# Windowed attention on one core: one stacked score matmul per bank, with four row terms refilled from DRAM for each key chunk

## The chip, the cores and the metric

One core of a Trainium2 chip runs the whole program. The metric is the device time of the program in microseconds (us). TensorE (PE) multiplies, VectorE (DVE) reduces and copies, ScalarE (ACT) takes exponentials and copies, GpSimd (POOL) does some elementwise work, SyncE (SP) issues most transfers; ACT has a DMA queue of its own.

## What is computed

Two residual blocks follow each other, x = x + attention(group_norm(x)), on x of shape (8, 32, 32, 192) in float32. In each, 12 heads of 16 channels attend over the 1024 tokens of an image, with a relative term for the key's row and one for its column:

```python
q, k, v = split(gn(x) @ w_qkv + b_qkv)          # (8 * 12, 1024, 16) each
attn = q @ k.T * 16 ** -0.5                     # (96, 1024, 1024)
rel_h = einsum("bhwc,hkc->bhwk", q4, Rh)        # q4: q as (96, 32, 32, 16)
rel_w = einsum("bhwc,wkc->bhwk", q4, Rw)
attn = attn.reshape(96, 32, 32, 32, 32) + rel_h[..., :, None] + rel_w[..., None, :]
out = softmax(attn.reshape(96, 1024, 1024)) @ v
return out @ w_proj + b_proj
```

## The kernel before

**Groups, units, pieces.** Four heads of one image are a group: three groups an image, six a round of the loop (two images), 48 in eight rounds over both layers. For a group the main loop runs 32 units (`UNITS`), one for each key chunk c of 128 keys and head j (u = 4 c + j). A unit has three steps: two halves of 512 queries, and for j of 1 and 2 the product of the chunk before with V (`pv`). Between them stand pieces of other work (`BODY[s][u][step]`): for the next group the row maxima (`max`, 64 banks a group, from unit 4 on, and `turn`), V (`v`, `vt`); for the group after it q and k (`qk`, units 17 and 18) and the tables' relative terms (`rel`, units 24, 26, 28 and 30); for the group before it the normalisation (`norm`), and once an image the projection (`proj`), the image's transposes (`xt`) and group norm (`gn`). `round_pieces` writes this order out by fixed weights; every engine follows it. It is the same before and after the change.

**Scores.** One matmul has 128 rows to contract, and the scores need more: q and k are split in two float32r parts each, and the relative terms are carried by rows too (32 for the key's column, 32 for its row, each with a fine part), against rows of zeros and ones in the key stack. So `scores` (line 844) multiplies the key stack kk first with the query stack qa (coarse parts), then with qb (fine parts and, in row 32, the negative row maximum), both with 128 rows, 512 columns into one of three banks `ps_s`:

```python
for m, stack in enumerate((qa[p], qb[p])):
    last = nc.tensor.matmul(ps_s[n % BANKS][:], kk[p][:, j, P * c:P * c + P], stack[:, j, cols],
                            start=m == 0, stop=m == 1)
```

ACT takes the exponential of each bank into a ring of six units (line 498), and `exps` lets PE reuse the bank. `scores_for_max` (line 826) multiplies qa with kk for the row maxima of the next group, transposed, into one of the three banks `ps_m` that all pieces share; DVE reduces each (line 608). `rel_scores` (line 810) makes the relative terms; ACT rounds them into rel_a (line 459), DVE takes the rest into rel_b (line 603).

**Stacks.** qa, qb and kk are there twice (p), for this group and the next. SP fills them at the beginning of each group's units by `fill_stacks` (line 258): for each head six transfers into qa and kk (semaphore `ak_placed[j]`, for which PE waits at the first maximum bank of that head), then four into qb (`b_placed`, for which PE waits at a group's first score and POOL in `parts`, line 409). The rows of zeros and ones of kk are copied once, before the loop (line 297). `place_max` (line 277) puts each head's maxima into qb. DVE's `heads_of_qk` (line 583) and ACT's `rel_heads` (line 453) wait for `ak_placed` before they overwrite their sources. SP issues in the order of its program: `place_max` of the last head, `fill_stacks`, loads of weights, storing and loading of the image, `place_max` of the other heads. ACT issues three small transfers a group (lines 472 to 477). Before the loop the same pieces prepare group 0, and q, k and relative terms of group 1 (`FIRST`).

## Time and profile before

| | before |
|---|---|
| runs, median of 3 | 4287.64 us (4273.89 to 4289.26) |
| profiled execution | 4277.18 us |
| its span, first to last instruction | 4275.4 us |
| mean granted TensorE clock | 0.965 |
| DMA, moved | 234.72 MB |
| HBM read, written | 23.95 MB, 14.14 MB |

The profile tells one execution. Busy time counts an engine's instructions; PE's are pipelined, so that two in a row overlap, and PEld is the load of weights that runs beside them. "Idle before" is what an engine waited ahead of a group of instructions, and the arrow names what ended the wait. The clock is the share of full speed that TensorE was granted (two levels, 1.2 and 2.4 GHz).

### The profile page before, as it was taken

To read this page: it belongs to the slowest core of one execution; us is meant where nothing else is said; L and a number is where in the kernel's file an instruction comes from. 1 tells how busy PE (TensorE), PEld (TensorE's weight loads), DVE (VectorE), ACT (ScalarE), POOL (GpSimd) and SP (SyncE) were. 2 spreads that over 40 slices of the span, in tenths; PEclk is the share of its full clock that TensorE was granted. 3 is DMA by queue.
4 is the path that set the end of the run, shared out by engine and by line. 5 is a ranking of instruction groups with operands and counts; after the bars stand their busy time and mean duration, and the time that the engine had idled before them with its cause. 6 is when DMAs were issued, how large, how long until landed. Compare 5 with 4: busy or idle time off the path is not lost.

```text
span 4275.4 us, 81554 instructions
## 1 busy us (share of the span) xinstructions
PE 4117.0 (96%) x27603; PEld 2510.2 (59%) x27603; DVE 2786.4 (65%) x4762; ACT 2046.6 (48%) x3423; POOL 407.8 (10%) x192
## 2 busy tenths in 40 slices
PE   3999999999999999999999999999999999999998
PEld 1555655656656665656555666565656556656665
DVE  4766666666657666676666667666666666667665
ACT  0245454554545445454544555455454444545444
POOL 3010001000100010010000100010010001000100
PEclk6799999999999999999999999999999999999999
DMA  3212332133223322322232223212422232223222
GB/s 92 53 36 44 78 51 54 36 72 62 39 59 62 61 42 51 76 41 53 57 59 53 41 65 66 54 36 59 74 39 54 46 67 56 39 68 61 53 42 46
DMA packets 134189, 234.72 MB, mean 55 GB/s; under 512 B 45700, under 2 KB 86684, under 8 KB 133724
## 3 DMA queue, kind: packets, MB, share of 16 engines
q1 hardware_dynamic: 114320, 226.43, 26.8%
q10 hardware_dynamic: 19404, 2.41, 0.5%
q8 instruction: 253, 4.15, 0.4%
q14 instruction: 212, 1.74, 0.2%
HBM read 23.95 MB, written 14.14 MB: 9 GB/s over the span
## 4 chain that ended last, share of the span: by engine, by line
PE 90%; DVE 5%; DMA 2%; issue 1%; ACT 1%; SPq 0%; POOL 0%; ACTq 0%; DVEq 0%; POOLq 0%
PE ps_s L855 32%; PE ps_m L831 19%; PE ps_u L866 18%; PE ps_m L823 9%; PE ps_m L789 4%; DVE mx L608 3%; PE ps_m L885 2%; PE ps_m L798 2%; DMA rsum<-rec_b 1%; PE ps_m L838 1%; PE ps_m L871 1%; DVE rel_b L603 1%; PE ps_m L754 1%; ACT rel_a L459 1%; PE ps_m L778 1%
## 5 line engine op out<-in xcount | busy, mean ns | idle before, releaser
L498 ACT ACTIVATE probs<-ps_s 128x512 f32<-128x512 f32 x3072 | 1793.1, 598 | 1611.8 <-PE ps_s L855 1035.4
L608 DVE TENSOR_REDUCE mx<-ps_m 128x1 f32<-128x512 f32 x3136 | 2043.8, 685 | 312.9 <-PE ps_m L831 300.8
L831 PE MATMUL ps_m<-kk,qa 128*128 128x512 f32 x3136 | 1350.2, 444 | 26.0 <-DVE rel_b L603 19.9
L855 PE MATMUL ps_s<-qa,kk 128*128 128x512 f32 x3072 | 1281.5, 417 | 19.0 <-issue 18.8
L855 PE MATMUL ps_s<-qb,kk 128*128 128x512 f32 x3072 | 1225.3, 399 | 0.0
L831 PEld LDWEIGHTS ps_m<-kk,qa 128*128 128x128 f32 x3136 | 593.2, 193 | 692.5 <-issue 434.4
L866 PE MATMUL ps_u<-probs,vv 128*32 128x512 f32 x6176 | 839.3, 616 | 26.7 <-DVE att L704 26.2
L855 PEld LDWEIGHTS ps_s<-qa,kk 128*128 128x128 f32 x3072 | 589.4, 192 | 211.6 <-issue 84.8
L855 PEld LDWEIGHTS ps_s<-qb,kk 128*128 128x128 f32 x3072 | 589.5, 192 | 108.8
L603 DVE TENSOR_TENSOR rel_b<-ps_m,rel_a 128x512 fp32r<-128x512 f32 x200 | 183.2, 917 | 519.5 <-ACT rel_a L459 519.5
L823 PE MATMUL ps_m<-qx,tab 128*128 128x32 bf16 x9600 | 426.9, 205 | 31.5 <-POOL qx L416 31.2
L823 PEld LDWEIGHTS ps_m<-qx,tab 128*128 128x128 bf16 x9600 | 400.8, 105 | 86.5 <-issue 52.3
L414 POOL TENSOR_TENSOR rel_b<-qk,qx 64x1024 f32<-64x1024 f32 x50 | 121.7, 2434 | 2632.4 <-DVE qx L586 2593.9
L459 ACT ACTIVATE rel_a<-ps_m 128x512 fp32r<-128x512 f32 x200 | 169.3, 847 | 342.3 <-PE ps_m L823 342.3
L866 PEld LDWEIGHTS ps_u<-probs,vv 128*32 128x32 f32 x6176 | 123.1, 109 | 300.6 <-issue 153.4
L621 DVE COPY att<-ps_u 128x1024 f32<-128x1024 f32 x49 | 60.0, 1225 | 280.3 <-PE ps_u L866 280.3
L789 PE MATMUL ps_m<-xn,wqkv 128*128 128x512 f32 x400 | 189.9, 598 | 9.3 <-issue 9.3
L416 POOL TENSOR_TENSOR qx<-rel_b,qp 64x1024 bf16<-64x1024 f32 x50 | 132.0, 2639 | 252.7 <-DVE qp L596 252.7
L447 ACT ACTIVATE qk<-ps_m,kscale 128x512 f32<-128x512 f32 x100 | 68.9, 689 | 135.5 <-PE ps_m L789 135.5
L418 POOL TENSOR_TENSOR qk_b<-qk,qk_a 128x1024 fp32r<-128x1024 f32 x50 | 119.0, 2381 | 0.0
L789 PEld LDWEIGHTS ps_m<-xn,wqkv 128*128 128x128 f32 x400 | 76.2, 191 | 68.0 <-issue 59.7
L885 PEld LDWEIGHTS ps_m<-wo,att 128*128 128x128 f32 x680 | 104.3, 193 | 6.0 <-issue 1.8
(85 smaller groups left out, 1229.3 us busy)
## 6 DMA issues: line engine op xcount, KB each, us to landing
qa<-rel_a SPq DMA_DIRECT2D x392, 128.0 KB, 3.1
qb<-rel_b SPq DMA_DIRECT2D x98, 512.0 KB, 12.7
qa<-qk_a SPq DMA_DIRECT2D x392, 64.0 KB, 2.6
qb<-qk_b SPq DMA_DIRECT2D x98, 256.0 KB, 6.7
out_x<-xtok SPq DMA_DIRECT2D x17, 768.0 KB, 3.9
kk<-qk_a SPq DMA_DIRECT2D x196, 64.0 KB, 2.5
kk<-qk_b SPq DMA_DIRECT2D x196, 64.0 KB, 2.6
xtok<-out_x SPq DMA_DIRECT2D x9, 768.0 KB, 4.9
```

The costliest lines, as they stand in the source:

```text
L414: nc.gpsimd.tensor_tensor(q_rest[0:GC, :], qk[0:GC, :], qx[0:GC, 0, :], ALU.subtract).then_inc(rest_ready, 1)
L416: nc.gpsimd.tensor_tensor(qx[0:GC, 1, :], q_rest[0:GC, :], qp2[:], ALU.subtract).then_inc(q3_ready, 1)
L459: nc.scalar.activation(dst, src, ACT.Copy).then_inc(rel_a_ready, 1)
L498: nc.scalar.activation(probs[:, unit % RING, HALF * step:HALF * step + HALF], ps_s[n % BANKS][:], ACT.Exp).then_inc(exp_done, 1)
L603: nc.vector.tensor_tensor(dst, src, heads, ALU.subtract).then_inc(free[no % BANKS], 1)
L608: nc.vector.tensor_reduce(mx[:, j, n // 2, n % 2:n % 2 + 1], bank[no % BANKS][:], AX.X, ALU.max).then_inc(free[no % BANKS], 1)
L789: last = nc.tensor.matmul(dst[:], wqkv[:, g, t, 0:P], xn[:, t, HALF * half:HALF * half + HALF], start=t == 0, stop=t == 1)
L823: last = nc.tensor.matmul(dst[:, 32 * k:32 * k + 32], tab[:, n // 2, m, win], q, start=m == 0, stop=m == 2)
L831: nc.tensor.matmul(dst[:], qa[p][:, j, P * (n // 2):P * (n // 2) + P], kk[p][:, j, HALF * (n % 2):HALF * (n % 2) + HALF], start=True, stop ...
L855: last = nc.tensor.matmul(ps_s[n % BANKS][:], kk[p][:, j, P * c:P * c + P], stack[:, j, cols], start=m == 0, stop=m == 1)
L866: last = nc.tensor.matmul(ps_u[r, cols], vv[p][:, c, r], probs[:, slot, cols], start=first, stop=last_chunk)
L885: last = nc.tensor.matmul(dst[:, col - HALF * n:col - HALF * n + width], att[:, g, P * t:P * t + P], wo[:, m, c:c + width], start=m == 0, ...
```

## The change

There is one query stack qs and one key stack ks. Rows 0 to 47 hold three products of the parts of q and k (coarse with coarse, coarse with fine, fine with coarse), row 48 the maximum, rows 49 to 56 the key row's terms (coarse and fine) of only the four image rows that a key chunk holds, rows 64 to 127 the key column's terms, coarse and fine. One matmul fills a bank. Since the four row terms differ from chunk to chunk, ACT issues for each unit but those of the last chunk a transfer of 8 rows x 1024 (32 KB) from a DRAM tensor d_h into rows 49 to 56, once both halves of the unit are multiplied (`next_h`); PE waits for it (`h_placed[j]`) at the same head's next chunk. The maxima have stacks of their own, qm and km, 80 rows, filled once a group (`place_m`) and not doubled. SP first saves q, k and the relative terms into DRAM tensors (`save_qk`, `save_w`, `save_h`) and places them from there into qs and ks (`place_k`, `place_q`, `place_w`, `place_h`). SP's transfers are no longer issued in one run but spread over the units: up to unit 21 it waits for most units' scores before it issues the next.

```diff
-MAXROW = 32
-RELROW = (64, 96)
-N_AK = 6
-N_B = 4
+QROWS = 3 * HD
+MAXROW = QROWS
+HROW, KH = MAXROW + 1, P // W
+WROW = 64
+M_W, M_H, M_ROWS = HD, HD + W, HD + W + H
+N_M, N_S = 4, 9
+N_QK = 6
...
+            def place_m(j, half):
+
+                if half == 0:
+                    sp.dma_start(qm[0:HD, j, :].bitcast(F32), qk_a[j:GC:HPG, :]).then_inc(m_placed[j], 16)
+                    sp.dma_start(km[0:HD, j, :].bitcast(F32), qk_a[GC + j:P:HPG, :]).then_inc(m_placed[j], 16)
+                else:
+                    sp.dma_start(qm[M_W:M_W + W, j, :].bitcast(F32), rel_a[0][j:P:HPG, :]).then_inc(m_placed[j], 16)
+                    sp.dma_start(qm[M_H:M_H + H, j, :].bitcast(F32), rel_a[1][j:P:HPG, :]).then_inc(m_placed[j], 16)
+
+            def save_qk(n):
+
+                q, k = slice(0, GC), slice(GC, P)
+                rows = slice(HD * n, HD * n + HD)
+                q_part, k_part = (qk_a, qk_a, qk_b)[n], (qk_a, qk_b, qk_a)[n]
+                sp.dma_start(d_q[rows].rearrange("c j t -> (c j) t"), q_part[q, :]).then_inc(qk_saved, 16)
+                sp.dma_start(d_k[rows].rearrange("c j t -> (c j) t"), k_part[k, :]).then_inc(qk_saved, 16)
+
+            def save_w(a):
+                sp.dma_start(d_w[a].rearrange("w j t -> (w j) t"), (rel_a, rel_b)[a][0][:]).then_inc(w_saved, 16)
+
+            def save_h(p, a):
+                sp.dma_start(d_h[p, :, a].rearrange("c h j t -> c (h j) t"), (rel_a, rel_b)[a][1][:]).then_inc(h_saved, 16)
+
+            def place_k(p, j):
+                sp.dma_start(ks[p][0:QROWS, j:j + 2, :].bitcast(F32), d_k[:, j:j + 2]).then_inc(s_placed, 16)
+
+            def place_q(p, j):
+                sp.dma_start(qs[p][0:QROWS, j:j + 2, :].bitcast(F32), d_q[:, j:j + 2]).then_inc(s_placed, 16)
+
+            def place_w(p, j):
+                sp.dma_start(qs[p][WROW:P, j, :].bitcast(F32), d_w[:, :, j].rearrange("a w t -> (a w) t")).then_inc(s_placed, 16)
+
+            def place_h(p, done):
+
+                sp.wait_ge(h_saved, 16 * 2 * (done + 1))
+                sp.dma_start(qs[p][HROW:HROW + 2 * KH, :, :].bitcast(F32), d_h[p, 0].rearrange("a h j t -> (a h) j t")).then_inc(s_placed, 16)
...
+                    place_m(0, 0)
+                    sp.wait_ge(qkb_ready, group + 2)
+                    place_m(0, 1)
+                    for u in range(UNITS):
+                        c, j = u // HPG, u % HPG
+                        if u < 22 and u not in (13, 17, 21):
+
+                            sp.wait_ge(scores_ready, i * (GPR * UNITS * 2) + 2 * (s * UNITS + u) + 2)
+                        if u < 2 * (HPG - 1):
+                            place_m(1 + u // 2, u % 2)
+                        if u in (6, 7, 8):
+                            save_qk(u - 6)
+                        if u in (9, 10):
+                            save_w(u - 9)
+                        if u == 11:
+                            save_h(p, 0)
+                        if u == 12:
+                            save_h(p, 1)
+                        if u == 13:
+                            sp.wait_ge(qk_saved, 16 * N_QK * (group + 2))
+                        if u in (13, 15):
+                            place_k(p, u - 13)
+                        if u in (14, 16):
+                            place_q(p, u - 14)
+                        if u == 17:
+                            sp.wait_ge(w_saved, 16 * 2 * (group + 2))
+                        if u in (17, 18, 19, 20):
+                            place_w(p, u - 17)
+                        if u == 21:
+                            place_h(p, group + 1)
...
+            def next_h(p, c, j):
+                act.dma_start(qs[p][HROW:HROW + 2 * KH, j, :].bitcast(F32),
+                              d_h[p, c + 1, :, :, j].rearrange("a h t -> (a h) t")).then_inc(h_placed[j], 16)
...
                             act.wait_ge(scores_ready, i * (GPR * UNITS * 2) + n + 1)
+                            if step and u // HPG < CHUNKS - 1:
+                                if u == 0:
+                                    act.wait_ge(h_saved, 16 * 2 * (i * GPR + s + 1))
+                                next_h(s % 2, u // HPG, u % HPG)
...
-                nc.tensor.matmul(dst[:], qa[p][:, j, P * (n // 2):P * (n // 2) + P], kk[p][:, j, HALF * (n % 2):HALF * (n % 2) + HALF],
+                nc.tensor.matmul(dst[:], qm[0:M_ROWS, j, P * (n // 2):P * (n // 2) + P],
+                                 km[0:M_ROWS, j, HALF * (n % 2):HALF * (n % 2) + HALF],
                                  start=True, stop=True).then_inc(full[no % BANKS], 1)
...
+                if c and half == 0:
+                    pe.wait_ge(h_placed[j], (group * (CHUNKS - 1) + c) * 16)
                 exps(i * (2 * GPR * UNITS) + n + 1 - BANKS)
                 cols = slice(HALF * half, HALF * half + HALF)
-                for m, stack in enumerate((qa[p], qb[p])):
-                    last = nc.tensor.matmul(ps_s[n % BANKS][:], kk[p][:, j, P * c:P * c + P], stack[:, j, cols],
-                                            start=m == 0, stop=m == 1)
-                last.then_inc(scores_ready, 1)
+                nc.tensor.matmul(ps_s[n % BANKS][:], ks[p][:, j, P * c:P * c + P], qs[p][:, j, cols],
+                                 start=True, stop=True).then_inc(scores_ready, 1)
```

What waited for `ak_placed` or `b_placed` waits for `m_placed`, `qk_saved`, `w_saved` or `h_saved` instead: DVE in `heads_of_qk` and `rel_tails`, ACT in `rel_heads`, POOL in `parts`. Before the loop SP issues `place_m` for all heads, then the saves (six of q and k, then column and row terms in turn), then the placing back. POOL sets five more masks ahead of the loop and clears two stacks for four. The image is stored at unit 22 and its successor loaded at unit 26 of the same group; before, both came right after the stacks.

## Rows read from the trace of the kernel before

**Rows 1.** Page: span; busy time, share and instructions of each engine.

```profile
span 4275.4 us, 81554 instructions
...
PE 4117.0 (96%) x27603; PEld 2510.2 (59%) x27603; DVE 2786.4 (65%) x4762; ACT 2046.6 (48%) x3423; POOL 407.8 (10%) x192
```

**Rows 2.** Page, chain that ended last: shares of the span by line.

```profile
PE ps_s L855 32%; PE ps_m L831 19%; PE ps_u L866 18%; PE ps_m L823 9%; PE ps_m L789 4%; DVE mx L608 3%; PE ps_m L885 2%; PE ps_m L798 2%; DMA rsum<-rec_b 1%; PE ps_m L838 1%; PE ps_m L871 1%; DVE rel_b L603 1%; PE ps_m L754 1%; ACT rel_a L459 1%; PE ps_m L778 1%
```

**Rows 3.** Page, costliest groups: xcount, busy, mean ns, idle before.

```profile
L608 DVE TENSOR_REDUCE mx<-ps_m 128x1 f32<-128x512 f32 x3136 | 2043.8, 685 | 312.9 <-PE ps_m L831 300.8
...
L855 PE MATMUL ps_s<-qb,kk 128*128 128x512 f32 x3072 | 1225.3, 399 | 0.0
```

**Rows 4.** Chain in order of time: start us, us, what; one group.

```profile
2474.85 0.46 PE ps_s L855 x2
...
2527.29 2.77 PE ps_m L823 x48
...
2530.30 1.13 ACT rel_a L459
2531.45 1.14 DVE rel_b L603
```

**Rows 5.** Windows: eight stretches of four units of one group.

```profile
core 0: us, PE busy (x) PEld busy (x) DVE busy (x) ACT busy (x) POOL busy (x), PEclk, DMA share, GB/s
2465.78:2474.60 8.82, 8.66 (x46) 3.95 (x45) 2.57 (x5) 5.16 (x10) 0.00 (x0) 1.00 0.21 77
2474.60:2483.06 8.46, 8.46 (x45) 5.13 (x44) 7.14 (x14) 4.55 (x8) 0.00 (x0) 1.00 0.36 134
2483.06:2492.13 9.07, 9.07 (x45) 5.26 (x44) 7.46 (x13) 4.49 (x10) 0.00 (x0) 1.00 0.90 137
2492.13:2504.59 12.46, 12.46 (x73) 8.99 (x71) 8.13 (x15) 4.66 (x9) 0.00 (x0) 1.00 0.63 74
2504.59:2518.29 13.70, 13.70 (x63) 8.11 (x62) 8.08 (x14) 6.08 (x11) 2.09 (x1) 1.00 0.38 115
2518.29:2526.66 8.37, 8.37 (x43) 5.04 (x42) 8.24 (x15) 4.79 (x9) 3.86 (x3) 1.00 0.01 1
2526.66:2541.20 14.54, 13.82 (x137) 9.66 (x136) 6.90 (x12) 6.61 (x11) 1.48 (x1) 1.00 0.01 2
2541.20:2551.70 10.50, 10.50 (x137) 6.90 (x136) 6.54 (x11) 5.94 (x11) 0.00 (x0) 1.00 0.01 3
```

**Rows 6.** Windows (columns as in rows 5): the whole main loop.

```profile
157.68:4251.00 4093.32, 4025.53 (x27009) 2454.91 (x27008) 2686.88 (x4593) 2034.41 (x3408) 367.65 (x160) 0.98 0.28 55
```

**Rows 7.** Timeline, ACT: start us, us, what, xcount, [idle before, releaser].

```profile
2483.70 0.57 ACTq L477 DMA_DIRECT2D rsum<-rec_b  x1
2484.44 2.06 ACT L498 ACTIVATE probs<-ps_s 128x512 f32<-128x512 f32 x4 [0.78 <-PE ps_s L855]
```

**Rows 8.** DMA issues: xcount, KB each, median us to landing.

```profile
qa<-rel_a SPq DMA_DIRECT2D x392, 128.0 KB, 3.1
...
wqkv<-in_w_qkv SPq DMA_DIRECT2D x27, 192.0 KB, 13.1
```

**Rows 9.** DMA, 13 to 24 us (onehot rows), then 2488 to 2502 us (qb).

```profile
DMA packets 834, 2.96 MB, mean 269 GB/s; under 512 B 112, under 2 KB 112, under 8 KB 834
...
DMA packets 493, 1.42 MB, mean 102 GB/s; under 512 B 69, under 2 KB 197, under 8 KB 492
```

**Rows 10.** SP's first stack transfer (timeline); longest wait of POOL for a DMA.

```profile
72.62 1.15 SPq L266 DMA_DIRECT2D qa<-qk_a  x2
...
POOL rel_b L414 <- DMA qb<-rel_b: 38.5, 1, 38.5
```

**Rows 11.** Windows (as rows 5): before the loop; a table piece; behind it.

```profile
118.87:157.68 38.81, 38.39 (x65) 18.05 (x66) 38.41 (x69) 0.00 (x0) 0.00 (x0) 0.50 0.00 0
...
1587.43:1590.15 2.72, 2.72 (x50) 2.72 (x49) 0.91 (x3) 0.70 (x2) 0.79 (x1) 1.00 0.00 0
1590.15:1593.97 3.82, 3.82 (x14) 2.58 (x11) 2.28 (x3) 2.37 (x4) 0.00 (x0) 0.55 0.01 4
```

More of the change, by code:

```diff
@@ L123 @@
                 BODY_NO[_s, _piece] = len(FIRST_NO) + len(BODY_NO)
+PLACE_AT = [[min(next(u for u in range(UNITS) if ("turn", j) in sum(BODY[s][u], [])) + 1, UNITS - 1)
+             for j in range(HPG - 1)] for s in range(GPR)]
 PER_ROUND = len(BODY_NO)
@@ L308, in _ @@
             read(sp, FIRST_NO[0, ("rel", 3)], 0)
-            fill_stacks(0, 0)
+            for j in range(HPG):
+                place_m(j, 0)
+                place_m(j, 1)
+            sp.wait_ge(qkb_ready, 1)
+            for n in range(3):
+                save_qk(n)
+            for a in range(2):
+                save_w(a)
+                save_h(0, a)
+            sp.wait_ge(qk_saved, 16 * N_QK)
+            for j in (0, 2):
+                place_k(0, j)
+                place_q(0, j)
+            sp.wait_ge(w_saved, 16 * 2)
+            for j in range(HPG):
+                place_w(0, j)
+            place_h(0, 0)
             for j in range(HPG - 1):
@@ L348, in _ @@
-                    if s == 0:
-                        with sp.If(i < B // 2):
-                            load_wo(0)
-                        with sp.Else():
-                            load_wo(1)
-                    for j in range(HPG - 1):
-                        place_max(j, p, BODY_NO[s, ("turn", j)], i)
+                    place_m(0, 0)
[27 more added lines that the diff above has]
+                            place_h(p, group + 1)
+                        if u == 22 and s % GPI == 2:
+                            read(sp, BODY_NO[s, ("norm", 1)], i)
+                            pack()
+                        if u == 5 and s in (2, 3, 4):
+                            with sp.If(i < B // 2 - 1):
+                                written(sp, BODY_NO[s, ("v", 0)], i)
+                                load_w(0, (s + 1) % GPI)
+                                if s == 4:
+                                    load_tab(0)
+                            with sp.Else():
+                                written(sp, BODY_NO[s, ("v", 0)], i)
+                                load_w(1, (s + 1) % GPI)
+                                if s == 4:
+                                    load_tab(1)
+                        if u == 22 and s % GPI == 0:
+                            read(sp, BODY_NO[s, ("proj", 2)], i)
+                            sp.dma_start(o_img[bass.ds((2 * i + s // GPI + B - 1) % B, 1)][0],
+                                         xtok[(s // GPI + 1) % 2][:]).then_inc(x_stored, 16)
+                        if u == 26 and s % GPI == 0:
+                            image = 2 * i + s // GPI
+                            old = xtok[(s // GPI + 1) % 2]
+                            with sp.If(image < B - 1):
+                                sp.wait_ge(x_stored, image * 16 + 16)
+                                sp.dma_start(old[:], x_img[bass.ds((image + 1) % B, 1)][0]).then_inc(x_loaded, 16)
+                            with sp.Else():
+                                sp.wait_ge(x_stored, image * 16 + 16)
+                                sp.dma_start(old[:], o_img[bass.ds((image + 1) % B, 1)][0]).then_inc(x_loaded, 16)
+                        if u == 25 and s == 0:
+                            with sp.If(i < B // 2):
+                                load_wo(0)
+                            with sp.Else():
+                                load_wo(1)
+                        for turned in range(HPG - 1):
+                            if u == PLACE_AT[s][turned]:
+                                place_max(turned, p, BODY_NO[s, ("turn", turned)], i)
```

105 lines of the change are left out of this document (40 added, 65 removed).

## The prediction

> **What bounds the kernel now.** I read the page's busy times first. TensorE (PE) is busy 96% of the span, VectorE (DVE) 65%, ScalarE (ACT) 48% [rows 1]. The chain that ended last, by line, says what PE's time is made of: the score matmuls of line 855 hold 32% of it, the maximum matmuls of line 831 19% [rows 2]. So PE looks like the bound and line 855 like its largest part. The mean duration of a score matmul, 399 ns [rows 3], is not its price, because matmuls overlap. The chain in order of time gives the price: a bank's pair costs 0.46 us of it, 0.23 us a matmul [rows 4].
>
> A share of the whole hides what happens stage by stage, so I cut one group of the main loop into eight stretches of four units [rows 5] (a unit is one head and one key chunk, so a stretch is eight score banks). PE fills every stretch, but DVE fills the sixth nearly as fully (8.24 of 8.37 us) and the second and third to more than 80%. That is the main thing to see: in those stretches DVE, which reduces the maximum banks, is just behind PE, and PE has three of those banks to run ahead in. The 48 groups take 4093 us of the span [rows 6], 85.3 us each; the one cut up takes 85.9.
>
> **The removed matmuls.** 3072 of them go [rows 3], 64 a group, eight a stretch: 8 x 0.23 = 1.84 us less PE work in each stretch, 14.7 us a group. If PE stayed the bound everywhere, that would be 48 x 14.7 = 706 us. The matmul that remains has 128 rows, as each of the two had; the maximum matmul has 80 rows for 128 but the same 512 columns, so I take its time as unchanged.
>
> DVE's work is not touched. A stretch can therefore not be shorter than the longer of PE's rest (its length less 1.84) and DVE's busy time [rows 5]: 6.98, 7.14 (DVE), 7.46 (DVE), 10.62, 11.86, 8.24 (DVE), 12.70, 8.66. The sum is 73.7 us. Of the 14.7 us, 2.5 are lost here.
>
> **Waits that shorten less than the work.** After a table piece (line 823, 2.77 us) the chain goes to ACT (1.13) and DVE (1.14) before PE has a bank again [rows 4]. Score matmuls that ran in that shadow save nothing. There are four such pieces a group, up to three score banks in each shadow: 0 to 2.8 us; I take 1.5, since the chain takes this road after only some of them. In the second and third stretch DVE still starved for 1.3 and 1.6 us while PE was the bound [rows 5]; three banks will not remove all of that. Between 0 and 2.9 us I take 1.0.
>
> **ACT's new transfers.** 28 a group. An issue holds ACT's queue 0.57 us, and the exp behind it starts only when it is over [rows 7]. Each stands ahead of the exp of a unit's second half. If nothing hid them, four would add 2.3 us to ACT's busy time of a stretch, which with the one issue that the second stretch has already and the two of the third passes the lengths above in the first three: 7.4 for 6.98, 7.4 for 7.14, 7.9 for 7.46, in all 1.2 us. If all lie beside the exp already running, 0. I take 0.6. Behind a late exp stand PE's next score (three banks) and the product with V.
>
> **The refill's wait.** The refilled rows must land before the same head's scores of the next chunk. From the end of a unit to its head's next turn is a stretch less its own unit, about 7.1 - 0.9 = 6.2 us in the short ones. Against that stand 0.6 us for the exp ahead on ACT and the landing. SP's 128 KB transfer lands 3.1 us after its issue in the median; the 192 KB load of weights, issued from DRAM behind the copies into qb, 13.1 us [rows 8]. With 3.1 the sum is 3.7, and the wait is nothing. With 13.1, 13.7 stands against the four intervals in which SP also moves stacks (units 6 to 21; 7.46, 10.62, 11.86 and 8.24 us, less 0.9): 7.1 + 4.0 + 2.7 + 6.4 = 20 us a group. A refill is 32 KB on a queue with little else, so it is nearer the first row; I take 0.5.
> By the Trainium skill (DMA: Bandwidth & Descriptors, Queues, rings and completion order) an engine takes turns between the queues, a packet from each, so that a refill would not stand behind SP's backlog; by that rule this term is 0 and the group 0.5 us shorter.
>
> **The bulk of SP's transfers.** A group moved 3.7 MB into the stacks and now moves about 8.9 (place_m 1.6, saves 3.7, placing back 2.7, refills 0.9). The 16 engines moved 269 GB/s copying 96 partitions to 96, but 102 GB/s copying into a few rows of qb [rows 9]. At 269 the 8.9 MB take 33 us of a group, at 102 they take 87. Saves write DRAM and resemble the first; placing back and the refills (3.6 MB) go to few rows and may resemble the second: 36 + 20 = 56 us, under 77. So it costs nothing, if spread over the group as the program does; its cover is the group's own length. SP's waits for units stand ahead of nothing that is due sooner than a stretch. The first heads' rows of qm and km come first, as the rows of qa did.
>
> **Before the loop.** POOL waited 38.5 us for the last copies into qb, behind the 28 transfers that begin at 72.62 [rows 10]. Now it waits for the second save_w, the 25th issue and a write to DRAM instead of to few rows. Between 0 and 15 us are saved; I take 11. Extra masks on POOL and four one-time copies lie under DVE's work on the tables; if not, some 5 us.
>
> **The sum.** 73.7 + 1.5 + 1.0 + 0.6 + 0.5 = 77.3 us for 85.9, so 8.6 a group, 413 in 48 groups, and 11 before them. The profiled execution took 4277.2 us: 4277 - 413 - 11 = 3853, say **3855 us**. That execution is 10 us under the median of the runs shown, which the range covers.
>
> **Rivals.** (1) **PE remains the bound**: the banks absorb DVE's long stretches. For it: PE is busy 96% of the span although DVE fills the sixth stretch. Against: that stretch, where DVE alone needs 8.24 us. It gives 4277 - 706 = 3571, to 3690 with DVE's 2.5 us a group. (2) **Refills partly late**: landing 8 to 9 us under SP's traffic. The four intervals give 3.3 to 5.3 us, the group becomes 80.1 to 82.1, the time 3990 to 4085. (3) **Refills late enough to be slower**: the same place, between a unit's scores and its head's next chunk. From a landing of about 10.2 us the intervals eat the whole 8.6; at 11 us they cost 11.8, the group is 89 and the time about 4430. For it: the 13.1 us of rows 8. Against: that load stood in the same queue as the copies. (4) **The clock falls more often.** After a table piece the granted clock was 0.55 for 3.8 us, and in the stretch before the loop, where DVE set PE's pace, it stayed at 0.50, 1.2 GHz [rows 11]. One such fall costs 3.82 x 0.45 = 1.7 us; the loop's mean of 0.98 [rows 6] is one of them in each group (0.02 x 85.3 = 1.7). Three more a group, where PE now waits for DVE, make it 82.5 us and 4105.
> The Trainium skill (TensorE: Matmul & The Clock Gate, A second HAM failure mode: psum-queue depth-cycling) tells of exactly such idling between groups of matmuls; the trace bears it out before the loop and, inside it, only behind table pieces.
> (5) **The change does not do what it says**: the one matmul costs as much as two. Nothing in rows 4 speaks for it; 4277, no change.
>
> **Chances.** Forecast 0.55 (3690 to 3960), rival 1 0.13, rival 2 0.15, rival 3 0.08, rival 4 0.07, rival 5 0.02. Half a per cent, 21 us, is about what a measurement of this kernel can tell from no change. Forecast, 1, 2 and most of 4 are faster: 0.87; same 0.03; slower 0.10, with what the clock could cost beyond three falls. The range reaches from the bottom of the forecast, with the edge of rival 1, to rivals 2 and 4: 3670 to 4110. The forecast's own range is 3690 to 3960: all the low ends together, of the small terms and of the prologue, would give 3676 and all the high ones 4047, and they will not all fall to one side.
>
> **What would show it.** Score matmuls on line 855 halved in number, still 0.23 us apart; the maximum matmuls waiting for DVE's reduction in the second, third and sixth stretch; DVE's busy time unchanged near 2790 us and 90% of the shorter loop's stretches there; little PE idle released by a refill (a DMA from d_h); POOL's wait before the loop near 27 us. I am wrong if waits of PE for refills are over 1 us a group, if the granted clock falls under 0.93, or if ACT, not DVE, releases PE's scores.

## The result, and the profile after

The changed kernel took 4121.5 us (median of 4 runs, 4118.1 to 4129.1), the kernel before beside it 4288.5: a ratio of 0.962 (0.958 to 0.965). So 167 us were won where 424 to 433 were forecast, and the time lies 11 us above the top of the range. The profiled execution took 4118.1 us.

The page of the changed kernel: span; busy times; granted clock in 40 slices; the chain that ended last by engine and by line; the groups of the reductions, the maximum matmuls and the score matmuls; then the maximum matmuls of the kernel before.

```profile
span 4116.4 us, 77932 instructions
...
PE 3734.8 (91%) x24531; PEld 1961.5 (48%) x24531; DVE 2720.2 (66%) x4762; ACT 1977.5 (48%) x3423; POOL 404.4 (10%) x195
...
PEclk7799999999999999998989999999898999999998
...
PE 58%; DVE 18%; DMA 11%; issue 6%; ACT 4%; ACTq 2%; SPq 1%; DVEq 0%; POOL 0%; POOLq 0%
PE ps_u L960 14%; PE ps_m L924 13%; DVE mx L701 11%; PE ps_s L950 10%; PE ps_m L916 10%; DMA rsum<-rec_b 4%; PE ps_m L882 4%; DMA qs<-d_h 4%; PE ps_m L979 2%; DVE rel_b L696 2%; ACT rel_a L541 2%; PE ps_m L891 2%; DMA sums<-att 2%; ACT probs L588 1%; PE ps_m L965 1%
...
L701 DVE TENSOR_REDUCE mx<-ps_m 128x1 f32<-128x512 f32 x3136 | 1983.6, 681 | 316.6 <-PE ps_m L924 309.0
L924 PE MATMUL ps_m<-km,qm 80*128 80x512 f32 x3136 | 1476.8, 483 | 118.0 <-DVE rel_b L696 57.5
L950 PE MATMUL ps_s<-qs,ks 128*128 128x512 f32 x3072 | 1296.3, 440 | 76.4 <-ACT probs L588 41.7
...
L831 PE MATMUL ps_m<-kk,qa 128*128 128x512 f32 x3136 | 1350.2, 444 | 26.0 <-DVE rel_b L603 19.9 <-DVE mx L608 5.6
```

The score matmuls are half as many and their share of the chain fell from 32% to 10%, so the change does what it says. But a maximum matmul now lasts 483 ns in the mean where it lasted 444, with the same 512 columns: matmuls that follow a wait overlap less, and more of them run at the lower clock (0.63 to 0.80 us each in the seventh stretch of the group below, against 0.40 to 0.50 at full clock). Besides DVE's reductions, the chain has two DMAs of 4% each: the refills (d_h), and one whose wait the forecast never priced, the reciprocals of the softmax sums (rec_b), although [rows 2] had it with 1%.

The group cut up in [rows 5], the same group of the changed kernel (windows view, same columns), then its whole main loop:

```profile
2375.96:2383.67 7.71, 6.87 (x39) 2.46 (x37) 2.39 (x5) 4.63 (x10) 0.00 (x0) 1.00 0.25 83
2383.67:2390.84 7.17, 6.93 (x38) 3.64 (x36) 6.51 (x14) 4.35 (x9) 0.00 (x0) 1.00 0.89 141
2390.84:2403.19 12.35, 8.95 (x37) 4.71 (x36) 8.15 (x15) 4.84 (x9) 0.00 (x0) 0.89 0.83 257
2403.19:2414.35 11.16, 11.16 (x64) 7.81 (x63) 7.35 (x13) 4.49 (x8) 0.00 (x0) 0.97 0.61 167
2414.35:2427.09 12.74, 12.30 (x55) 6.52 (x54) 8.23 (x15) 5.93 (x10) 2.02 (x1) 1.00 0.58 124
2427.09:2434.68 7.59, 7.05 (x35) 3.39 (x35) 7.46 (x14) 4.45 (x8) 3.35 (x3) 1.00 0.72 201
2434.68:2450.44 15.76, 14.87 (x130) 9.15 (x129) 7.29 (x13) 6.39 (x10) 2.02 (x1) 0.78 0.22 64
2450.44:2459.59 9.15, 9.03 (x129) 5.44 (x129) 6.18 (x11) 5.44 (x11) 0.00 (x0) 1.00 0.02 7
...
156.21:4092.30 3936.09, 3643.84 (x23937) 1906.23 (x23936) 2620.07 (x4593) 1965.34 (x3408) 365.69 (x160) 0.92 0.48 121
```

The forecast gave 77.3 us for this group, and it takes 83.6. Six stretches lie within about 1 us of the bounds that were summed; one of them, the sixth, lies under its bound (7.59 for 8.24), since only 7.46 us of DVE's work fell into it this time. Two do not: the third (12.35 for 7.46) and the seventh (15.76 for 12.70, longer than before the change). The loop's granted clock is 0.92 where it was 0.98.

**The third stretch.** The timeline of the changed kernel there, transfers and PE's product with the reciprocals alone:

```profile
2391.79 0.77 ACTq L559 DMA_DIRECT2D rsum<-rec_b  x1
2392.42 1.19 SPq L284 DMA_DIRECT2D d_k<-qk_b  x1
2392.82 0.93 ACTq L562 DMA_DIRECT2D qs<-d_h  x1
...
2396.27 0.72 SPq L287 DMA_DIRECT2D d_w<-rel_b  x1
...
2400.17 0.66 PE L965 MATMUL ps_m<-rsum,spread 128*128 128x512 f32 x1 [2.70 <-DMA rsum<-rec_b]
```

The 16 KB of reciprocals, issued at 2391.79, release PE 8.4 us later. PE's stream is in a fixed order, so all that stands behind that product waits too. In the same stretch the DMA engines moved 257 GB/s (the window above; the best rate of [rows 9] is 269): SP's saves. The kernel before had such waits too, though few. PE's waits there for the reciprocals (total us, times, longest; 6.7 us of them are after the last group), then the issue and the product of one such group:

```profile
PE ps_m L871 <- DMA rsum<-rec_b: 23.9, 5, 6.7
...
2311.13 0.79 ACTq L477 DMA_DIRECT2D rsum<-rec_b  x1
...
2324.22 0.79 PE L871 MATMUL ps_m<-rsum,spread 128*128 128x512 f32 x1 [5.63 <-DMA rsum<-rec_b]
```

There the reciprocals came 13.1 us after their issue, with no refill on ACT's queue and SP's copies into qb beside them.

**The seventh stretch.** The chain in order of time there (start us, us, what):

```profile
2435.08 2.88 PE ps_m L916 x48
...
2438.27 1.07 ACT rel_a L541
...
2439.45 1.12 DVE rel_b L696
...
2440.62 0.80 PE ps_m L924
2441.42 1.86 PE ps_u L960 x8
2443.28 0.73 PE ps_m L924
2444.01 0.43 PE ps_s L950
2444.43 2.77 PE ps_m L916 x48
```

It is the road of [rows 4]: table piece, ACT's copy, DVE's subtraction, and only then a bank for PE. But behind the piece a maximum matmul takes 0.73 to 0.80 us and a product with V 1.86 (1.06 elsewhere), because the granted clock has fallen. The windows view from the piece's end to the next piece:

```profile
2437.75:2444.23 6.48, 5.96 (x20) 2.35 (x17) 3.07 (x5) 2.56 (x4) 0.00 (x0) 0.51 0.38 125
```

Which waits of PE a cure would have to shorten is the next view: PE's waits in the changed kernel (total us, times, longest), and POOL's longest for a DMA.

```profile
PE ps_m L924 <- DVE rel_b L696: 57.5, 84, 1.4
PE ps_m L965 <- DMA rsum<-rec_b: 49.2, 22, 6.7
PE ps_s L950 <- ACT probs L588: 41.7, 60, 1.4
PE ps_m L924 <- DVE mx L701: 36.6, 78, 1.1
PE ps_m L932 <- DVE nmax L705: 34.0, 41, 0.8
...
PE ps_s L950 <- DMA qs<-d_h: 11.7, 24, 1.4
...
POOL rel_b L496 <- DMA d_w<-rel_b: 33.6, 1, 33.6
```

One group may not be typical, so this table has the means over all 48 groups for each stretch, worked out from the start of every unit's first score matmul in the trace (the "all away" and "control" rows are experiments told below):

```
us a group in stretch   1     2     3     4     5     6     7     8    sum   at half clock
before               9.03  8.78  9.85 10.14 12.76  8.43 15.20 11.09  85.28   3.3
after                8.05  8.03 10.29  9.48 12.23  7.79 16.26  9.87  82.00  12.3
saves later          8.00  8.30  8.89  9.21 11.84  8.10 16.17  9.85  80.37  10.4
 + no refills        8.00  7.84  8.68  9.21 11.84  7.79 16.35  9.87  79.59  11.1
 + half maxima       7.55  7.72  8.38  8.32 11.16  6.63 16.04  9.78  75.58   9.0
 + contiguous reads  7.54  7.70  8.39  8.32 11.16  6.63 11.21  9.75  70.68   2.0  (all away)
control              8.85  8.78 10.38 10.14 12.52  8.42 11.44 11.04  81.57   1.3
```

The control's row is of its longest run, 4077.9 us where the median is 4054.8; its third stretch holds most of PE's 43.4 us of waits for reciprocals in that run.

### The profile page after: what moved, and what is told of

It reads as the page before. It is cut to its first block, busy times and chain, and to the rows that moved or that the text cites. A ratio compares the mean times of both kernels' runs of the same rounds, so it can differ in the third digit from the quotient of the medians.

```text
span 4116.4 us, 77932 instructions
## 1 busy us (share of the span) xinstructions
PE 3734.8 (91%) x24531; PEld 1961.5 (48%) x24531; DVE 2720.2 (66%) x4762; ACT 1977.5 (48%) x3423; POOL 404.4 (10%) x195
## 3 DMA queue, kind: packets, MB, share of 16 engines
q1 hardware_dynamic: 159984, 438.91, 41.7%
## 4 chain that ended last, share of the span: by engine, by line
PE 58%; DVE 18%; DMA 11%; issue 6%; ACT 4%; ACTq 2%; SPq 1%; DVEq 0%; POOL 0%; POOLq 0%
PE ps_u L960 14%; PE ps_m L924 13%; DVE mx L701 11%; PE ps_s L950 10%; PE ps_m L916 10%; DMA rsum<-rec_b 4%; PE ps_m L882 4%; DMA qs<-d_h 4%; PE ps_m L979 2%; DVE rel_b L696 2%; ACT rel_a L541 2%; PE ps_m L891 2%; DMA sums<-att 2%; ACT probs L588 1%; PE ps_m L965 1%
## 5 line engine op out<-in xcount | busy, mean ns | idle before, releaser
L588 ACT ACTIVATE probs<-ps_s 128x512 f32<-128x512 f32 x3072 | 1730.8, 597 | 1547.4 <-PE ps_s L950 1023.9
L701 DVE TENSOR_REDUCE mx<-ps_m 128x1 f32<-128x512 f32 x3136 | 1983.6, 681 | 316.6 <-PE ps_m L924 309.0
L924 PE MATMUL ps_m<-km,qm 80*128 80x512 f32 x3136 | 1476.8, 483 | 118.0 <-DVE rel_b L696 57.5
L950 PE MATMUL ps_s<-qs,ks 128*128 128x512 f32 x3072 | 1296.3, 440 | 76.4 <-ACT probs L588 41.7
L924 PEld LDWEIGHTS ps_m<-km,qm 80*128 80x128 f32 x3136 | 621.7, 201 | 995.9 <-DVE mx L701 365.0
L960 PE MATMUL ps_u<-probs,vv 128*32 128x512 f32 x6176 | 901.2, 658 | 26.7 <-DVE att L797 26.2
L950 PEld LDWEIGHTS ps_s<-qs,ks 128*128 128x128 f32 x3072 | 606.0, 202 | 279.4 <-ACT probs L588 120.2
L727 DVE TENSOR_TENSOR att<-att,ps_m 128x512 f32<-128x512 f32 x98 | 66.7, 682 | 69.3 <-PE ps_m L965 69.3
L979 PE MATMUL ps_m<-wo,att 128*128 128x192 f32 (+2 forms) x680 | 106.2, 308 | 1.2 <-DVE att L727 1.2
```

What stands on the lines that cost most here:

```text
L588: nc.scalar.activation(probs[:, unit % RING, HALF * step:HALF * step + HALF], ps_s[n % BANKS][:], ACT.Exp).then_inc(exp_done, 1)
L701: nc.vector.tensor_reduce(mx[:, j, n // 2, n % 2:n % 2 + 1], bank[no % BANKS][:], AX.X, ALU.max).then_inc(free[no % BANKS], 1)
L924: nc.tensor.matmul(dst[:], qm[0:M_ROWS, j, P * (n // 2):P * (n // 2) + P], km[0:M_ROWS, j, HALF * (n % 2):HALF * (n % 2) + HALF], start=Tr ...
L950: nc.tensor.matmul(ps_s[n % BANKS][:], ks[p][:, j, P * c:P * c + P], qs[p][:, j, cols], start=True, stop=True).then_inc(scores_ready, 1)
L960: last = nc.tensor.matmul(ps_u[r, cols], vv[p][:, c, r], probs[:, slot, cols], start=first, stop=last_chunk)
L979: last = nc.tensor.matmul(dst[:, col - HALF * n:col - HALF * n + width], att[:, g, P * t:P * t + P], wo[:, m, c:c + width], start=m == 0, ...
```

## The experiments

Two theories stood at the start. C: the clock that falls around the table pieces took the gain. T: the new transfers took it. The runs came in batches, each with runs of the kernel before, whose median moved between 4265 and 4288 us from batch to batch; so differences across batches are good to about 10 us.

**PE's old work with the new transfers.** Every score matmul is issued twice:

```diff
-                nc.tensor.matmul(ps_s[n % BANKS][:], ...).then_inc(scores_ready, 1)
+                for _ in range(2 if True else 1):
+                    last = nc.tensor.matmul(ps_s[n % BANKS][:], ...)
+                last.then_inc(scores_ready, 1)
```

> The changed kernel, with every score matmul issued twice into the same bank, so that PE has before's work and the transfers are the new ones (the same result). Theory C: low clock back near 3.3 us a group; the time is before's, 4288 us, with 0 to 1 us a group for waits: 4280 to 4340 us. Theory T: the transfers cost what was missed, 4 to 5 us a group, on top of before's time: about 4480 us.

It took 4295.9 us, 1.004 (1.002 to 1.007) of the kernel before, inside C's band and far from T's 4480. Under the old PE work all the new transfers cost 0.4%. What they cost after the change they cost only because PE's cover is gone.

**The clock, first try.** The same with `u in (23, 24, 25, 26, 27)` in place of `True`.

> The changed kernel, with the score matmul of units 23 to 27 issued twice into the same bank (10 more matmuls a group, 480 in all; the same result). Theory C (clock): with half the score matmuls gone, PE's work around the two slow table pieces of units 24 and 26 is thin, and the granted clock stays at 1.2 GHz there for longer (12.3 us a group after the change, 3.3 before). More work there then gives the clock back: low time down by 5 us a group or more, the seventh stretch from 16.3 to about 15.2 us, the whole about 4070 us (0.950 of before). Theory T (transfers): the loss lies in waits for the new transfers, and the 10 matmuls cost 10 x 0.23 = 2.3 us a group: about 4230 us (0.987).

The half-clock time fell from 12.3 to 4.6 us a group and the seventh stretch from 16.26 to 15.25, although it holds more matmuls; yet the time was 4121.5 us (0.965, 0.961 to 0.969), as without it and as neither theory had it. The third stretch was 0.4 us longer in that profile. So this could not settle C; it was repeated on a kernel without late reciprocals, below.

**Refills away.** No refill is issued or waited for; later chunks use chunk 0's rows.

```diff
-                if c and half == 0:
-                    pe.wait_ge(h_placed[j], (group * (CHUNKS - 1) + c) * 16)
...
-                            if step and u // HPG < CHUNKS - 1:
...
-                                next_h(s % 2, u // HPG, u % HPG)
```

> The changed kernel without the refills: ACT issues no transfer into rows 49 to 56 and PE waits for none, so that all key chunks use the row terms of the first. Theory T: the chain of the changed kernel holds 4% of refills and 2% of ACT's queue, some 200 us, and the time falls to 3920 to 3980 us (0.92). Theory C: refills cost PE's 12 us of direct waits and late exps of 0.1 to 0.6 us a group, 15 to 45 us in all: 4075 to 4105 us (0.953).

4012.2 us (0.939, 0.936 to 0.942): 109 us less, between the two bands. Most of it is in the third stretch (10.29 to 8.97), although PE waits for refills only 11.7 us in all. The waits for the reciprocals went instead. That stretch of this kernel, group as above:

```profile
2324.50:2333.41 8.91, 8.02 (x38) 3.63 (x37) 7.51 (x14) 4.86 (x10) 0.00 (x0) 1.00 0.97 321
```

SP's saves run there at 321 GB/s and the reciprocals, without refills around them on ACT's queue, are in time.

**Saves later.** Saving q, k and the terms moves from units 6 to 12 to units 11 to 17, placing from 13 to 21 to units 18 to 26.

```diff
-                        if u in (6, 7, 8):
-                            save_qk(u - 6)
-                        if u in (9, 10):
-                            save_w(u - 9)
+                        if u in (11, 12, 13):
+                            save_qk(u - 11)
+                        if u in (14, 15):
+                            save_w(u - 14)
...
```

> The changed kernel, with SP's saves and the placing back five units later (saves in units 11 to 17, placing back from unit 18), so that ACT's transfer of the reciprocals (unit 8, used in unit 10) lands before them. If the saves delay it, PE's waits for rsum<-rec_b (49 us in all, 82 for its weight load) go, the third stretch falls by 1.3 us and the time to 4050 to 4075 us (0.947). Rival: the delay comes from the transfers of qm and km or of the refills in ACT's own queue, and nothing changes: 4120 us; or the placing back is late for the next group and the time rises above 4130 us.

4050.2 us (0.947, 0.944 to 0.950), 71 us less, as expected; PE's waits for the reciprocals fell to 6.9 us. So after the change it takes both to make them late, refills on their own queue and saves on SP's; either cure is enough. The Trainium skill (DMA: Bandwidth & Descriptors, Queues, rings and completion order) says that each DMA engine takes turns between queues. The traces agree only in part: SP's saves alone, at 321 GB/s, did not delay ACT's 16 KB, but in the kernel before SP's copies into qb alone did, by the 13.1 us above. So the prediction's step from that rule, that a transfer on ACT's queue would not stand behind SP's backlog, doesn't hold in general. How the two queues share an engine no run here shows.

**Saves later, and no refills** (both edits):

> The kernel with the later saves, without the refills: chunks 1 to 7 use the four row terms of chunk 0, nothing is transferred into them and nothing waits for it. Theory N (the refills harm only by standing, with the saves, ahead of the reciprocals' transfer, and the later saves have cured that): 4040 to 4055 us, no change against the later saves. Theory D (the refills also cost directly: PE's 22 us of waits for them, and 28 issues on ScalarE a group, each 0.27 us or more): 4050 - 22 to 4050 - 48 x 28 x 0.03, which is 4010 to 4030 us.

4000.4 us (0.934, 0.932 to 0.936): theory D's way, and 10 us beyond its band. Refills cost 50 us of their own in the second, third and sixth stretch.

**Saves later, and the second matmul in units 23 to 27** (both edits):

> The kernel with the saves five units later (4050.2 us; its 7th stretch took 16.17 us a group, 9.55 of them at half clock), and the score matmul issued twice in units 23 to 27, as before the change. Theory C (the clock that falls around the table pieces costs time): the half-clock time falls from 10.4 to about 3 us a group, and the 7th stretch loses the 1.0 us that it lost with the saves at their old place, with nothing given back in the 3rd stretch: 4050 - 48 x 1.0 = 4002 us (3985 to 4020), ratio 0.932 to 0.941. Theory T (the added matmuls cost what the clock gives back, and the earlier run was right that nothing is won): 4040 to 4060 us.

4015.9 us (0.938, 0.935 to 0.941), inside C's band: half-clock time 10.4 to 3.3 us a group, seventh stretch 16.17 to 15.26. The fallen clock cost more than ten matmuls a group cost to keep it up; 34 us net. What it cost by itself lies above that, by at most the price of the ten matmuls (48 x 2.3 = 110 us if nothing hid them).

**Contiguous table pieces.** The two pieces in units 24 and 26 read every 32nd column of the q parts; here they read 32 columns that lie together. Once with the later saves, once on the changed kernel as it is, once on the kernel before:

```diff
-                        q = q[:, :, at] if n < 2 else q[:, at, :]
+                        q = q[:, at, :]
```

> The kernel with the later saves; the two table pieces that read every 32nd column of the q parts (units 24 and 26, 2.9 us each in the trace of before at full clock) read contiguous columns as the other two do (1.36 us each): the column terms are then those of other tokens. Theory P (the 7th stretch is bound by TensorE reading these pieces, and nothing else stands there): 2 x 1.54 = 3.1 us a group less at full clock: 4050 - 148 = 3902 us, and with the half clock of 9.55 us in that stretch gone as well, up to 48 x 4.5 more: 3690 to 3930 us; of these, 3900 if the clock stays low and 3750 if it comes back. Theory R (the 7th stretch waits for what follows the pieces, ScalarE's and VectorE's copies of each, so that a faster piece waits longer): 4000 to 4050 us.

> The changed kernel as it is, with only the two strided table pieces reading contiguous columns (the column terms are then those of other tokens). If the cost of the late reciprocals and that of the table pieces add up: 4121 - (4050 - 3859) = 3930 us (3915 to 3950), ratio 0.914 to 0.923, near the bound of my forecast's range from within; the 7th stretch 12.2 us instead of 16.3, and PE's waits for the reciprocals as before, near 50 us. If the two hide each other in part: 3950 to 4050.

> The kernel before the change, with the two strided table pieces reading contiguous columns (the column terms are then those of other tokens): a control for how much of that gain has nothing to do with the change. Theory C (the strided pieces are dearer after the change, since the clock falls around them only there): 2 x 1.54 us a group at full clock and at most half of 2.6 us of half clock: 4282 - 48 x 3.1 to 4282 - 48 x 4.4, which is 4070 to 4135 us, against the 191 us that the kernel with later saves won by it. Theory G (it is as dear before): 4282 - 191 = 4091, inside the same range, so what tells is the half-clock time of the 7th stretch and its length: under C it falls by less than 4.0 us, from 15.2 to 11.3 or more.

3858.6 us (0.902, 0.899 to 0.904), 3909.6 (0.915, 0.912 to 0.917) and 4090.1 (0.956, 0.955 to 0.958). The gain is 191, 212 and 187 us. With the later saves the seventh stretch fell by 4.0 us, inside theory P, but the clock that came back (0.964) brought nothing near the 3750 us that I had given for it. On the changed kernel as it is, the ratio lies inside its band, and PE still waits 40.4 us for the reciprocals: the two costs about add up. Before the change the seventh stretch fell by 3.8 us, which hardly tells C from G. Most of the price of the strided read was there before the change and is no loss of it; 4 to 25 us are dearer after it here, little against the 10 us between batches, and more where nothing else hides them (below). The half-clock time falls to 3.9 us a group in the changed kernel and from 3.3 to 0.5 in the one before.

**The same with all values in place.** GpSimd writes a copy of the q parts ordered by column (by a product with ones, into the memory of `qk`), and the column pieces read it in units 28 and 30, behind the row pieces.

```diff
+                by_w = qx[:].rearrange("p a (h w) -> p a w h", w=W)
+                ...
+                nc.gpsimd.tensor_tensor(qw.rearrange("p a (w h) -> p a w h", w=W), by_w, one, ALU.mult).then_inc(qw_ready, 1)
...
-                        q = qx[:, part, :].rearrange("p (h w) -> p h w", w=W)
-                        q = q[:, :, at] if n < 2 else q[:, at, :]
+                        src = qx[:, part, :] if n < 2 else qw[:, part, :]
```

> The kernel with the later saves, with all its values: GpSimd writes a copy of the q parts in which the tokens of one column of the image lie together, and the two pieces for the column terms read 32 contiguous columns of it; they are moved behind the two pieces for the row terms (units 28 and 30), so that the copy has time. If the strided read and the half clock around it made the 7th stretch long, this gives what the kernel with contiguous reads and other values gave: 3859 us (3845 to 3885), with the granted clock back at 0.96. GpSimd's three operations on 1024 columns took 2.4 to 2.6 us each, so the copy of 2048 is an estimate of 5 us beside the other engines, ending before unit 28. Rival: the copy ends late, and the third piece waits for it: 48 us more for each microsecond of that wait, 3900 to 4000.

3941.2 us (0.922, 0.920 to 0.923): the fastest kernel here that leaves nothing out, 180 us under the changed one, but 82 us over the value expected. Two groups of its page, the copy and the pieces that read it:

```profile
L508 POOL TENSOR_TENSOR qk<-qx,vv 128x2048 bf16<-128x2048 bf16 x50 | 234.9, 4697 | 11.5 <-POOL qk_b L501 11.5
...
L925 PE MATMUL ps_m<-qk,tab 128*128 128x32 bf16 x4800 | 137.5, 178 | 8.9 <-POOL qk L508 8.9
```

The copy takes 4.7 us and PE waits for it 8.9 us in all, so the rival named for this run is not the cause. The seventh stretch is short (11.26 us), but the eighth takes 11.58 (9.98 with the other values) and the first 8.58 (8.01): the pieces with ACT's and DVE's 1.1 us copies now end the group. That the new order costs the 82 us fits, but no run tested it; nor did one test the refills, for which PE waited 83.1 us here and 40.3 with the other values.

**VectorE.** With the later saves, DVE reduces half of each bank, and exp's argument is scaled:

```diff
-                nc.vector.tensor_reduce(mx[...], bank[no % BANKS][:], AX.X, ALU.max)
+                nc.vector.tensor_reduce(mx[...], bank[no % BANKS][:, 0:HALF // 2], AX.X, ALU.max)
```

> The kernel with the later saves; each row maximum is taken over 256 of its 512 columns, and exp's argument is scaled by 0.01 so that no value overflows: VectorE has about 64 x 0.27 = 17 us less work a group, all else issues as before. Theory V (VectorE still sets the pace of stretches 2 to 6, directly or by handing back banks one piece at a time): these stretches come down towards TensorE's own busy time, from 8.3, 8.9, 9.2, 11.8 and 8.1 us to about 7.5, 8.3, 9.0, 11.4 and 7.4: 2.7 us a group and some of the 8th: 4050 - 130 to 4050 - 190, which is 3860 to 3920 us. Theory E (TensorE's own time with the drains between its short runs sets them): 4020 to 4050 us.

3967.4 us (0.928, 0.925 to 0.932): 83 us, between the bands. In place of DVE another wait led PE's list:

```profile
PE ps_s L950 <- DMA qs<-d_h: 64.8, 53, 3.9
```

So DVE's slack was taken up by the refills. That called for edits in pairs.

**All four away, and the control.** Later saves, no refills, contiguous pieces, half maxima; and the last two in the kernel before:

> The changed kernel with four suspects away at once: saves five units later, no refills and no wait for them (chunk 0's row terms stay), contiguous reads in all table pieces, row maxima over half the columns with exp's argument scaled by 0.01. Theory A (these four are all that keeps TensorE waiting beyond its own work, and they add up): 4121 - 71 - 50 - 212 - 83 = 3705 us (3680 to 3740). Theory B (with every other cost away, each stretch falls by the whole 1.84 us of its eight removed matmuls, as the forecast took for the stretches that TensorE bounds): the kernel before with the contiguous reads (4090 us) less 48 x 14.7, which is 3384 us (3370 to 3450). In between, 3450 to 3680: the stretches are still held by something that none of the four is.

> The kernel before the change with the same edits that don't belong to the change: contiguous reads in all table pieces, row maxima over half the columns, exp's argument scaled by 0.01. Before the change TensorE bounds every stretch, so VectorE's lighter work should win almost nothing there: 4090 - 0 to 4090 - 20, which is 4070 to 4090 us. Its TensorE times are those that the removed matmuls are to be taken from. If it falls under 4050 us, VectorE's pace cost time before the change too, and the gain that I put down to it after the change is partly not the change's.

3558.1 us (0.833, 0.829 to 0.836) and 4054.8 (0.948, 0.943 to 0.952). The control lies 15 us under its band: VectorE's work cost 35 us before the change too. Without the four, the removed matmuls bring 497 us; neither A (3705) nor B (3384) holds, and something else still holds the stretches. The chain of the changed kernel with all four away:

```profile
PE 77%; DVE 9%; ACT 6%; issue 4%; ACTq 1%; DMA 1%; SPq 1%; DVEq 0%; POOL 0%; POOLq 0%
```

PE holds most of it again (58% before the four edits), and DMAs 1%. The 147 us beyond A's sum may come from suspects that hide each other; two pairs test it:

> The kernel with the later saves (4050 us), without the refills (chunk 0's row terms stay) and with row maxima over half the columns (exp's argument scaled by 0.01); the table pieces read as before. The refills were worth 50 us alone, the maxima 83 us. If the two simply add: 4050 - 133 = 3917 us (3900 to 3935). If the 147 us by which all four together beat their sum come from this pair, the one hiding behind the other: 4050 - 133 - 147 = 3770 us (3750 to 3800). If from elsewhere: 3917.

> The kernel with the later saves (4050 us), with contiguous reads in all table pieces and row maxima over half the columns (exp's argument scaled by 0.01); the refills stay. Contiguous reads were worth 191 us alone, the maxima 83 us. If the two add: 4050 - 274 = 3776 us (3755 to 3795). If the 147 us that all four together won beyond their sum come from this pair: 3629 us (3610 to 3650), and the refills then cost about 50 to 75 us against the 3558 us of all four.

3801.0 us (0.888, 0.884 to 0.893) and 3740.2 (0.875, 0.870 to 0.879). The first is 116 us under its additive sum of 3917, the second only 36 under 3776; together about the 147. With half maxima the refills cost 166 us (3967 to 3801) instead of 50, and without refills VectorE costs 199 us (4000 to 3801) instead of 83.

**ScalarE.** What still keeps 497 from 706? Exp over 256 of 512 scores, in both kernels with all edits:

```diff
-                            nc.scalar.activation(probs[..., HALF * step:HALF * step + HALF], ps_s[n % BANKS][:],
+                            nc.scalar.activation(probs[..., HALF * step:HALF * step + HALF // 2], ps_s[n % BANKS][:, 0:HALF // 2],
```

> The changed kernel with the four suspects away (3558 us), and exp taken over the first 256 of each 512 scores (the rest of the probabilities keeps older values): ScalarE has about 64 x 0.27 = 17 us less work a group, TensorE's and VectorE's is the same. Theory S (what still keeps this kernel from the whole 706 us is ScalarE, which hands back the score banks late): against its control, the kernel before with the same edits, the gain rises from 497 us towards 706; this kernel 3380 to 3450 us. Theory P (it is not ScalarE: TensorE's short runs between its waits cost more for each matmul than a long run does): 3520 to 3560 us.

> The control: the kernel before the change with contiguous reads in all table pieces, row maxima over half the columns, exp's argument scaled by 0.01 (4055 us), and exp over the first 256 of each 512 scores. TensorE bounds it, so 4030 to 4055 us under either theory.

3548.0 and 4043.1 us (0.832, 0.829 to 0.834, and 0.948, 0.945 to 0.951): the gain is 495 us. Theory S falls; ScalarE's exp does not hold it. That the time lies in P's band does not show P's cause.

## Why the prediction was wrong, step by step

One path of single edits prices the steps: 4121, saves later 4050, no refills 4000, half maxima 3801, contiguous pieces 3558. The control's path is 4278, contiguous pieces 4090, half maxima 4055. What the change pays for an item is the difference between the paths. Another order of the same edits gives other prices: VectorE 83 us and refills 166, in place of 199 and 50; contiguous reads 191 to 243.

- **The direction** held: 167 us came. The 706 us of "0.23 us a matmul" came in no run, 497 at most.
- **"Waits that shorten less", DVE's part**: 2.5 + 1.0 us a group were taken, 168 us. Measured on this path: 199 - 35 = 164. The size is partly luck, as it hangs on the order; VectorE and refills together cost 249 - 35 = 214 for 221 taken. The place was wrong: the second and third stretch lost 0.4 us to it (table, "no refills" to "half maxima") where 1.75 were taken, the sixth 1.2 for 1.7, the fourth and fifth 1.6 where nothing was taken.
- **The refills**: 0.6 + 0.5 us a group were taken, 53 us. Measured: 50, luck again: PE's own waits for them, 0.24 us a group, were not the whole price, and they hid behind DVE: with DVE lighter they cost 166.
- **"The bulk of SP's transfers ... costs nothing, if spread over the group"** failed. The program spreads them, but the saves of units 6 to 12 meet the reciprocals' transfer of unit 8. I had checked the refills and the first heads' rows against that traffic and left out the small transfers that were already on ACT's queue: 71 us. Not all of it is the change's, as PE waited 23.9 us for the reciprocals before it too, and the control was not given that cure.
- **The table pieces' shadow** was mis-sized: 1.5 us a group. I took the top of my bounds to be 2.8, from banks that wait in the shadow at full clock. Contiguous reads are worth 243 us after the change and 188 before, so the strided read and its clock took 55 us more on this path. Even without them the seventh and eighth stretch fall by 0.2 and 1.3 us (control against all away) for 3.7: 2.2 us a group, 104 us. Together 159 for 72. Rival 4, the clock, had the fall right in amount (12.3 us a group at half clock for 3.3, about the three falls that it named). Its price, 5.1 us a group or 245 us, no run bears out: between 34 and 144 in the run that kept the clock up. So it is largely luck that its 4105 lies so near to 4121. Nor is idling what the trace shows ahead of these falls: PE was busy all through the strided piece [rows 11].
- **The sum of stretch bounds**, "the longer of PE's rest and DVE's busy time", failed as a value to reach. With every suspect away 209 of the 706 us are still missing, and besides the 104 just named 105 have no place. (The table, with the control's longest run, has 81 of them in the stretches without a table piece.) It is not ScalarE's exp. Nor is it the longer maximum matmul: its mean is back at 444 ns there, against 435 in the control. PE's busy time is 605 us under the control's (3291.7 for 3896.7), 0.20 us a removed matmul and not 0.23; and PE waits for DVE behind table pieces (rel_b) for 89.1 us where the control waits 34.5, which belongs with the 104. Why a removed matmul frees less than 0.23 us stays open.
- **Before the loop** 11 us were taken; the loop starts 1.5 us earlier and POOL waits 33.6 us, not 27.

The misses: 71 (reciprocals), 87 (table pieces), 105 (open), 10 (before the loop), less 7 that were over-priced, make 266 us, the distance from 3855 to 4121. They close because they are differences along one path and the open part is what is left; the sum is no test of them. Of the three signs named ahead, the clock (0.914 over the span) came; waits for refills stayed under 1 us a group, and ACT, first among what released PE's scores, did so for only 41.7 us in all.

One sum of the prediction is off: rival 3's group of 77.3 - 0.5 + 11.8 = 88.6 us gives about 4400 us and not 4430. Nothing hangs on it.

## What to carry to other kernels

When two limits lie close together, taking one away wins little until the other goes; price suspects in pairs, and run the kernel before with the same edit as a control, or you will charge the change with a cost that it only uncovered. When bulk transfers are moved, list every small transfer on any queue that something waits for at that time, not only those that the change adds. A sum of per-stage bounds is nearer to a floor than to a forecast: work moves from one stretch to another, and once PE no longer leads everywhere, each hand-over adds a little.

## What the hardware showed that I had not expected

A table piece of 48 matmuls over 32 columns took 2.9 us when it read every 32nd column, and 1.37 us when it read columns that lie together. The changed kernel's timeline, a column piece and a row piece:

```profile
2435.03 2.91 PE L916 MATMUL ps_m<-qx,tab 128*128 128x32 bf16 x48
...
2450.68 1.37 PE L916 MATMUL ps_m<-qx,tab 128*128 128x32 bf16 x48
```

The Trainium skill (Advanced Engine Details and Errata, Memory Cachelines) says that reads in SBUF slow down when each goes to another 16-byte line; here neighbours lie 64 bytes apart, and the trace agrees: 2.1 times as long. Where only the columns of the slow piece were made contiguous, on the changed kernel, it took 1.35 us. I had seen both durations before the change and taken them as given. And the granted clock follows the strided pieces: with nothing but their columns changed, the half-clock time fell from 12.3 to 3.9 us a group.
